# Six of a batch's twelve operand transfers are issued by POOL instead of SyncE

## The diff under test

SyncE keeps the six transfers of the high third and the maxima. The six of the middle and low thirds are issued by POOL behind its subtraction; they count on semaphores of their own, on which ScalarE (`high`) and TensorE (`pass1`) wait too.

```diff
-SENDS = 2 * PAIRS
+SOFT_PARTS = (1, 2)
+SOFT_SENDS = 2 * sum(part in SOFT_PARTS for part in Q_PART)
+SENDS = 2 * PAIRS - SOFT_SENDS
...
+        soft_in = [sem(f"s_soft_in{i}") for i in range(STACKS)]
...
-            def send_rest(b):
-                send_part(b, 1, s_mid)
-                send_part(b, 2, s_low)
...
             for b in range(BUFS):
                 send_high(b)
-                send_rest(b)
...
-                if BUFS <= s + 2 < B:
-                    send_rest(s + 2)
...
+            def send_soft(b):
+                p = b % BUFS
+                if b >= STACKS:
+                    pool.wait_ge(s_p2, NH * (b - STACKS + 1))
+                pool.wait_ge(s_low, b + 1)
+                for i in range(PAIRS):
+                    rows = slice(i * HD, (i + 1) * HD)
+                    if Q_PART[i] in SOFT_PARTS:
+                        pool.dma_start(qstack[b % STACKS][rows], parts[p][:, Q_PART[i], 0:HALF]).then_inc(soft_in[b % STACKS], 16)
+                    if K_PART[i] in SOFT_PARTS:
+                        pool.dma_start(kstack[b % STACKS][rows], parts[p][0:P:2, K_PART[i], HALF:PCOLS]).then_inc(soft_in[b % STACKS], 16)
...
                 if s in (9, 10, 11):
                     low(s - 9)
+                    send_soft(s - 9)
...
                 if BUFS <= s + 2 < B:
                     low(s + 2)
+                    send_soft(s + 2)
...
                     act.wait_ge(stack_in[(b - BUFS) % STACKS], 16 * SENDS * rounds(b - BUFS))
+                    act.wait_ge(soft_in[(b - BUFS) % STACKS], 16 * SOFT_SENDS * rounds(b - BUFS))
...
                     pe.wait_ge(stack_in[b % STACKS], 16 * SENDS * rounds(b))
+                    pe.wait_ge(soft_in[b % STACKS], 16 * SOFT_SENDS * rounds(b))
```

## What the kernel has to compute

```python
q = jnp.einsum('bnsd,neod->bneso', sx, wq)
k = jnp.einsum('bnsd,nod->bnso', sx, wk)
scores = jnp.einsum('bnesd,bntd->bnest', q, k) * d ** 0.5 + causal
att = jax.nn.softmax(scores, axis=-1)
qkv = jnp.einsum('bnest,bntd->bnesd', att, v)
...
mixed = jnp.einsum('bnsed,bnse->bnsd', out.reshape(b, nh, s, ne, d), gs)
hn = layernorm(mixed + resid, ln_g, ln_b)
```

## Baseline

| | |
|---|---|
| median of three runs | 421.82 us |
| the profiled execution: its own time / its span | 423.67 us / 421.9 us |
| PE, DVE, ACT, POOL busy | 80%, 66%, 47%, 37% of the span |
| PE busy from 110 to 360 us | 221.38 us of 250 |
| chain that ended last: PE / SyncE's queue | 37% / 31% of the span |
| one SyncE issue, median: qstack, kstack, maxima | 0.594, 0.598, 0.757 us |
| issue to landing, median: qstack, kstack by SyncE | 2.3, 1.9 us |
| transfers issued by POOL | 0.5 to 0.75 us each, 1.0% of the DMA engines |
| granted TensorE clock, mean | 0.918 of full speed |

### Its profile

How to read it: one execution, slowest core, us unless ns; L and a number is a source line. 1 busy time by engine, 2 the same in 40 slices (tenths; PEclk the granted TensorE clock), 3 DMA queues, 4 the chain that set the end, 5 groups by cost and what they waited for, 6 DMA issues and landing times.

```text
span 421.9 us, 8424 instructions
## 1 busy us (share of the span) xinstructions
PE 338.1 (80%) x2823; PEld 211.2 (50%) x2823; DVE 277.4 (66%) x740; ACT 198.1 (47%) x524; POOL 157.7 (37%) x205
## 2 busy tenths in 40 slices
PE   1678998696987887889889999888799988897350
PEld 1446766473554444554555655545465554554230
DVE  4736777625554573595749689679748967947745
ACT  1242676514444454555544565555536455565220
POOL 4440143408232234215511750551264064163434
PEclk9959999959799999999959999999979999999855
DMA  9530000222332232222222222222222222210001
GB/s 173 110 152 2 2 2 9 62 63 76 73 81 65 71 79 62 58 61 54 56 58 58 65 63 68 54 58 63 64 62 60 62 57 58 59 25 1 14 0 29
DMA packets 59612, 24.13 MB, mean 57 GB/s; under 512 B 33168, under 2 KB 58960, under 8 KB 59568
## 3 DMA queue, kind: packets, MB, share of 16 engines
q1 hardware_dynamic: 56272, 19.92, 20.9%
q10 hardware_dynamic: 2576, 2.59, 2.3%
q0 software_dynamic: 720, 1.08, 1.0%
HBM read 4.59 MB, written 1.08 MB: 13 GB/s over the span
## 4 chain that ended last, share of the span: by engine, by line
PE 37%; SPq 31%; DVE 9%; DMA 7%; issue 5%; ACT 3%; POOL 2%; ACTq 0%; DVEq 0%; POOLq 0%
SPq L569 14%; SPq L567 14%; DMA qstack<-mpartsT 7%; PE bank L1829 5%; PE bank L1856 5%; PE bank L1830 4%; PE bank L1843 2%; SPq L583 2%; PE bank L1784 2%; PE bank L1812 2%; PE bank L1648 1%; PE bank L1816 1%; PE bank L1664 1%; PE bank L1606 1%; PE bank L1936 1%
## 5 line engine op out<-in xcount | busy, mean ns | idle before, releaser
L1345 DVE TENSOR_REDUCE mx<-bank 128x4 f32<-128x512 f32 (+1 forms) x96 | 63.7, 685 | 48.2 <-PE bank L1816 48.2
L965 ACT ACTIVATE o_flat<-bank 128x512 f32<-128x512 f32 x128 | 75.0, 593 | 35.7 <-PE bank L1830 34.4
L657 POOL TENSOR_TENSOR parts<-rest,parts 128x388 bf16<-128x388 f32 x32 | 32.0, 999 | 120.8 <-ACT parts L892 120.8
L1829 PE MATMUL bank<-masks_sb 128*128 128x512 bf16 x128 | 50.6, 395 | 20.6 <-DMA qstack<-mpartsT 20.2
L1830 PE MATMUL bank<-qstack,kstack 99*128 99x512 bf16 x128 | 50.4, 394 | 0.0
L1812 PE MATMUL bank<-masks_sb 128*128 128x512 bf16 x96 | 38.7, 403 | 9.6 <-DMA kstack<-parts 4.7
L888 ACT ACTIVATE parts<-bank 128x388 bf16<-128x388 f32 x32 | 15.8, 495 | 62.4 <-PE bank L1696 62.4
L1816 PEld LDWEIGHTS bank<-kstack,qstack 96*128 96x128 bf16 x512 | 32.2, 101 | 15.7 <-issue 3.5
L1816 PE MATMUL bank<-kstack,qstack 96*128 96x128 bf16 (+1 forms) x512 | 39.2, 211 | 0.0
L1856 PE MATMUL bank<-k,o_flat 128*128 128x84 f32 x256 | 37.4, 292 | 0.0
L1856 PEld LDWEIGHTS bank<-k,o_flat 128*128 128x128 f32 x256 | 35.3, 204 | 2.6
(11 more groups left out here) (311 smaller groups left out, 674.1 us busy)
## 6 DMA issues: line engine op xcount, KB each, us to landing
qstack<-parts SPq DMA_DIRECT2D x192, 64.0 KB, 2.3
kstack<-parts SPq DMA_DIRECT2D x192, 16.5 KB, 1.9
arena<-in_txt SPq DMA_DIRECT2D x4, 256.0 KB, 10.5
h1c<-arena SPq DMA_DIRECT2D x8, 124.0 KB
k<-in_c ACTq DMA_DIRECT2D x1, 922.5 KB, 4.7
out<-arena SPq DMA_DIRECT2D x6, 128.0 KB, 2.2
arena<-in_masks ACTq DMA_DIRECT2D x1, 646.0 KB, 6.0
arena<-in_x SPq DMA_DIRECT2D x1, 512.0 KB, 7.9
```

The source lines that it names most:

```text
L657: pool.tensor_tensor(parts[b % BUFS][:, 2, :], rest[:], parts[b % BUFS][:, 1, :], ALU.subtract).then_inc(s_low, 1)
L965: act.activation(pT[:, n, :], banks[2 + n % 2][:, :], ACT.Exp).then_inc(s_ex, 1)
L1345: dve.tensor_reduce(dst, banks[k % 2][:, :].rearrange("p (a t) -> p a t", t=keys), axis=AX, op=ALU.max).then_inc(s_p1_free, 1)
L1829: pe.matmul(bank[:, :], ident_bf, mask_cols, start=True, stop=False)
```

## Expected

The prediction took SyncE's transfer issue and TensorE, in turn, to bound the kernel from 110 to 360 us. 421.8 less 23.4 us of waits plus 10 us of stall gave about 409, stated as 410 us (394 to 432).

## On the chip

New time over old: 1.0559, so slower.

The kernel became slower: 443.82 us, median of four runs (439.47 to 445.06), against 423.70 us for the kernel before, measured beside it (417.39 to 430.81); the ratio is 1.0559 (95% interval 1.0404 to 1.0713). Medians are of all runs of a kernel, while a ratio compares only runs within 1.5% of the fastest of their kernel. The profiled execution took 443.62 us, its span is 441.8 us.

The account below looks back on a forecast made before the run.

Parts of the forecast that it names:

- SyncE's queue binds, and its relief is worth 23.4 us: On SyncE, 110 to 360 us: with six transfers gone, TensorE's waits for maxima and operands go, 23.4 us at most.
- An issue on POOL takes 0.53 us: On POOL: each transfer it issues takes 0.53 us, so six add 3.2 us to every step.
- The chain from subtraction to mask grows from 11.4 to 17.8 us, and a group of four steps by 4.4 us: POOL, every fourth step: sends lengthen the chain from 11.4 to 17.8 us, stalling some seven groups 4.4 us each, 31 us.
- The stall overlaps waits for ScalarE and VectorE that are there now; I count a third of it, 10 us: On TensorE at the tail mask: the 31 us stall partly overlaps existing waits, so only 10 us is counted.
- The way to a slower kernel, 437 us: On POOL: issue nearer 1 us, chain 12 us longer a group, TensorE stalls every group; 437 us (over 2% slower: 0.22).
- The main sum: Whole kernel: 421.8 - 23.4 + 10, about 409 us, stated as 410 us.

## Afterwards

### Why the prediction failed

The prediction said 410 us (394 to 432), faster; the kernel took 443.8 us, slower. The main cause of the slowdown is that POOL's queue runs in order: in every fourth step the six issues hold it 3.76 us in front of stage C's deviations (reciprocal roots), for which VectorE stands with the row maxima of the scores still to split, so that TensorE stands for the split; and in the next step they hold it again in front of the tail tile's mask, for which TensorE stands too. With the transfers left out the kernel took 397.2 us; with idle work on POOL that held it nearly as long (3.7 us), and still no transfer, it took 434.6 us (424.6 to 439.2).

**SyncE's queue binds, and its relief is worth 23.4 us: right.** The two waits of TensorE that the prediction counted on are those for the maxima's rows (18.7 us) and for operands (4.7 us). With six transfers gone from SyncE and nothing put on POOL the kernel took 397.2 us, 25.6 us under the kernel before (422.8 us). In the kernel after, TensorE's wait for the maxima's rows went from 18.7 to 0.3 us, and none for `kstack` is left. The Trainium skill, in "Perfetto Trace Analysis", section "DMA Optimizations", says that balancing transfers across the engines that can issue them may help where descriptor generation is the bottleneck. The trace agrees on the relief; whether it helps in the end was decided on the engine that took the work over.

**An issue on POOL takes 0.53 us: right for the issue, short for the hold.** The 192 issues took 532 and 534 ns. But the first waits some 0.58 us for the subtraction's result, so the six hold POOL 3.76 us and not 3.2, and 4.34 to 6.35 us in four of the twelve places before a deviation or the mask behind it.

**The chain from subtraction to mask grows from 11.4 to 17.8 us, and a group of four steps by 4.4 us: right in place, too small.** The chain took 19.1 us. From the eleventh step on, four groups of four steps took 38.5, 43.8, 41.6 and 39.1 us in the kernel after and 32.9 to 33.1 us each with the transfers left out: 5.6 to 10.7 us more, 7.7 us in the mean. The lines are transposes of the maxima, one to a step: two of the kernel after, then two of the kernel without POOL's transfers. The 16 steps of the four groups lie between the lines of each pair:

```profile
181.05 0.24 PE L1846 MATMUL bank<-masks_sb,mparts 128*48 128x128 bf16 x1
...
344.11 0.24 PE L1846 MATMUL bank<-masks_sb,mparts 128*48 128x128 bf16 x1
```

```profile
174.77 0.24 PE L1848 MATMUL bank<-masks_sb,mparts 128*48 128x128 bf16 x1
...
307.05 0.24 PE L1848 MATMUL bank<-masks_sb,mparts 128*48 128x128 bf16 x1
```

**"The stall overlaps waits for ScalarE and VectorE that are there now; I count a third of it, 10 us": this step failed.** The forecast stall was 31 us in full, so 21 us of it had to vanish in such waits. In the kernel before they were 4.2 us from 110 to 360 us:

```profile
PE bank L1812 <- DVE mx L1345: 3.5, 3, 1.3
PE bank L1923 <- ACT arena L1002: 0.4, 1, 0.4
PE bank L1829 <- ACT o_flat L965: 0.3, 1, 0.3
```

They did not shrink either: in the kernel after the wait for VectorE's maxima, the first line, is 7.5 us. The price was 46.6 us (443.8 - 397.2) where 10 us was counted: besides the 21 us that did not vanish, the 31 us were themselves too small. Two things made the price larger than that:

- The prediction looked at the mask as the place where the chain meets TensorE. The chain met VectorE first. The late first deviation stopped VectorE (17.8 us from 110 to 385 us), and TensorE then stood 16.0 us for the split of the maxima, more than the 9.0 us for the mask. With the transfers moved behind the deviations the wait for the split went to 0.3 us and the time to 422.2 us. With the power in the deviations replaced by a multiplication, and the transfers in the same place, the wait for the mask stayed (10.2 us) and the time was 411.0 us.
- The clock. The granted clock had a mean of 0.918 before and 0.867 after, and the same matmuls took 17.3 us longer (338.1 to 355.4 us). Where POOL was not in the way, with the transfers left out (397.2 us) or issued by POOL only in the two steps of four without deviations or affine part (407.8 us), the clock stayed at 2.4 GHz through nearly all of stage B; with idle work on POOL the low stretches were back, without a transfer (mean clock 0.902 and 0.880 in the profiled runs with the shorter and the longer idle work). So they come with TensorE's stands behind POOL's hold; why the kernel after has still more of them was not isolated. In the Trainium skill's words ("TensorE: Matmul & The Clock Gate", part 1), "the default state is throttled, and activity releases the throttle"; the kernel after agrees: a 512-column matmul took 0.61 us, where 0.38 us is usual, some 1.5 us behind a stand of 2.52 us.

**The way to a slower kernel, 437 us, was near in time and wrong in reason.** It asked for issues of about 1 us. The issues took 0.53 us, and the kernel was slower than 437 us without it, so the nearness is luck. Its 437 us does not follow from its own terms either: a chain 12 us longer, less the 2 us by which it ended early, is 70 us over seven groups, which gives about 468 us, or about 422 us if a third is counted. (The main sum, 421.8 - 23.4 + 10, is 408.4 us; it was given as about 409.)

**What is settled and what is not.** Settled: the relief (25.6 us), the place of the loss (deviations, then mask), and that POOL's time in that place makes more than half of it without any transfer, 37.4 of 46.6 us by the medians. Not settled: the rest, 9 us by the medians (434.6 against 443.8 us) and about 20 us by the ratios to the kernel before (1.0074 against 1.0559). Part of it may lie in the four places where an issue stood and the hold grew to between 4.34 and 6.35 us, which the idle work (3.69 to 3.72 us in each place) does not have; what they are worth, and whether transfers add low-clock time of their own, was not isolated.

### What to carry to other kernels

When work moves to an engine that looks idle, lay it into that engine's order, not into its busy share: find the instructions that will stand behind it, and ask which in-order engine waits for each and what it still owes the bottleneck. Before a stall is discounted against waits that are there now, add those waits up: 21 us were to vanish in 4.2 us. Here the engine was free for the work in two steps of four, and giving it the transfers only there turned a loss of 5.6% into a gain of 3.8%.

### What the runs showed of the hardware

- Each of TensorE's six stands of 2.5 to 3.4 us for the split, once in four steps, was followed by a stretch at the lower clock, so a stall cost more than its length. Over the span the lower clock held for about 118 us in the kernel after, 69 us in the kernel before and 55 us with POOL issuing in two steps of four (from mean clocks of 0.867, 0.918 and 0.932).
- Transfers issued by POOL took about as long to land as SyncE's: 2.3 us on both for `qstack`, 2.2 against 1.9 us for `kstack`.
- POOL's power over 128 x 16 elements took 2.8 us, five issues' worth; with a multiplication in its place the kernel after took 411.0 us instead of 443.8 us.
